# Attention stage of a layer: probability transposes as 64-row halves, loops written out, SiLU by tanh

### What is the reference?

```python
ll = jnp.where(cm, einsum('bhnqd,bhnkd->bhnqk', qw, kw) * scale, NEG)   # 128 local keys
lg = jnp.where(gmask, einsum('bhsd,bhgd->bhsg', q, kg) * scale, NEG)    # 32 global keys
attn = softmax(concatenate([ll, lg], -1))
o = einsum('bhnqk,bhnkd->bhnqd', a_loc, vw) + einsum('bhsg,bhgd->bhsd', a_glob, vg)
s = xn + einsum('bse,ed->bsd', o, w_out)
return x + s * silu(ffn(xn))
```

### Which lines change?

A full 128-row transpose of a probability tile becomes two transposes of 64 rows. The upper and the lower rows go to two different PSUM banks, and a move then copies a bank of up to eight such halves. The five turns of a step (windows 0 to 3 and the global keys) become three rounds: windows 0 and 1, window 2, window 3 with the global keys. The first round lands in the score banks, the other two in the banks used before. DVE makes one of the six moves, ACT five. `settle` puts a no-operation in front of each window's transposes.

SiLU is written as 0.5 f (1 + tanh(f/2)): ACT takes a tanh where it took an exponential, and DVE no longer adds one and takes four reciprocals per batch. The split of `hT` into a high and a low part goes from ACT and DVE to POOL, into a second buffer; the copy of the global mask goes from DVE to POOL. The hardware loops over the batches are written out on all engines.

```diff
-            pT = sb("pT", [P, W, HG, P])
-            pTg = sb("pTg", [P, S])
+            pT = sb("pT", [P, W + 1, HG, P])
+            pTg = pT[:, W, :, :].rearrange("p w q -> p (w q)")
+            hTs2 = [hTs, sb("hTs1", [D, 2, S], F32R)]
...
+            RUNS = ((0, 1), (2,), (W - 1, W))
+            turn_banks = ((sx[0], sy[0]), xb, xb)
...
+            def turned_to(k, h):
+                u, n = RUNS[k][0], len(RUNS[k])
+                return pT[:, u:u + n, :, h * HP:(h + 1) * HP].rearrange("p u c q -> p (u c) q")
...
                 def scores(b, g, v):
                     if v == 0:
                         pe.wait_ge(a_evac, i * USES + 4)
                         pe.wait_ge(kg_ready, i + 1)
+                        wait_turned(pe, 0, i)
...
-                def turn(b, g, some, beside_project):
+                def turn(b, g, k):
                     i = b * G + g
-                    for u in some:
...
-                            t = pe.transpose(o[:, c * P:(c + 1) * P], src, ident[:])
-                        t.then_inc(turn_done, 1)
+                    if k == 0:
+                        pe.wait_ge(sy_read, i * W + 3)
+                    elif k == 1:
+                        if i == B * G - 1:
+                            wait_turned(pe, 2, i)
                         else:
+                            pe.wait_ge(a_evac, (i + 1) * USES + 2)
+                    else:
+                        wait_turned(pe, 1, i + 1)
+                    for n, u in enumerate(RUNS[k]):
+                        if u < W:
+                            pe.wait_ge(prob_ready, i * W + u + 1)
+                        settle(pe)
+                        for c in range(HG):
+                            for h in range(2):
+                                rows = slice(h * HP, (h + 1) * HP)
...
+                                t = pe.transpose(turn_banks[k][h][:, (n * HG + c) * HP:(n * HG + c + 1) * HP], src,
+                                                 ident[rows, rows])
...
-                with pe.Fori(1, B - 1) as b:
+                for b in range(1, B - 1):
...
+                def turned_high(b, g):
+                    dve.wait_ge(turn_done[0][1], b * G + g + 1)
+                    dve.tensor_copy(turned_to(0, 1), turned_from(0, 1)).then_inc(turn_evac[0][1], 1)
...
-                        dve.tensor_scalar(ef[:], ef[:], 1.0, None, ALU.add).then_inc(sf_ready, 1)
-                        dve.reciprocal(ef[:, part, :], ef[:, part, :]).then_inc(inv_ready, 1)
-                        dve.tensor_tensor(ff, ff, ef[:], ALU.mult).then_inc(silu_ready, 1)
+                        dve.scalar_tensor_tensor(ff, ef[:], 1.0, ff, ALU.add, ALU.mult).then_inc(silu_ready, 1)
...
-                    act.activation(ef[:], ff, ACT.Exp, scale=-1.0).then_inc(ef_ready, 1)
+                    act.activation(ef[:], ff, ACT.Tanh, scale=0.5).then_inc(ef_ready, 1)
...
# ACT, at the end of a step
-                    save_turned(b, g, (0, 1, 2))
+                    save_turned(b, g, 0, 0)
+                    if g == 0 and not first:
+                        tanh_part(b - 1)
+                    for h in range(2):
+                        save_turned(b, g, 1, h)
...
# POOL, after the second of the four divisions of a step
+                        if w == 1 and not last:
+                            if g in (1, 2):
+                                split_ahead(b + 1, g - 1)
+                            if g == G - 1:
+                                next_mask(b, g)
```

More of the change, by code:

```diff
@@ L1141, in stage3 @@
             sx, sy, xb, ob = bank[0:4:2], bank[1:4:2], bank[4:6], bank[6:8]
-            last_bank = (sx[0], sy[0])
+            last_bank = (sx[1], sy[1])
             USES = 6
-            TURNS = W + 1
+            RUNS = ((0, 1), (2,), (W - 1, W))
+            turn_banks = ((sx[0], sy[0]), xb, xb)
             a_done, a_evac, kg_ready, vgbd_ready = (sem(n) for n in
@@ L1150, in stage3 @@
             exp_done, rec_ready, prob_ready = (sem(n) for n in ("exp_done", "rec_ready", "prob_ready"))
-            turn_done, turn_evac, pv_done, o_evac = (sem(n) for n in ("turn_done", "turn_evac", "pv_done", "o_evac"))
+            turn_done = [[sem(f"turn{k}_done{h}") for h in range(2)] for k in range(len(RUNS))]
+            turn_evac = [[sem(f"turn{k}_evac{h}") for h in range(2)] for k in range(len(RUNS))]
+            pv_done, o_evac = sem("pv_done"), sem("o_evac")
             out_done, out_read, mask_set = sem("out_done"), sem("out_read"), sem("mask_set")
@@ L1154, in stage3 @@
             vg_done, vg_saved, e2_ready, wc = sem("vg_done"), sem("vg_saved"), sem("e2_ready"), sem("wc")
-            g_added, sf_ready, inv_ready, silu_ready = sem("g_added"), sem("sf_ready"), sem("inv_ready"), sem("silu_ready")
+            g_added, silu_ready = sem("g_added"), sem("silu_ready")
             prod_ready = sem("prod_ready")
@@ L1158, in stage3, with wait_turned, turned_from @@
             xf_loaded = sem("xf_loaded")
+            def wait_turned(eng, k, n):
+                for h in range(2):
+                    wait(eng, turn_evac[k][h], n)
+            def turned_to(k, h):
+                u, n = RUNS[k][0], len(RUNS[k])
+                return pT[:, u:u + n, :, h * HP:(h + 1) * HP].rearrange("p u c q -> p (u c) q")
+            def turned_from(k, h):
+                return turn_banks[k][h][:, 0:len(RUNS[k]) * HG * HP].rearrange("p (m q) -> p m q", q=HP)
             def project_bank(m, beside_output):
@@ L1180, in _ @@
                 load(0)
-                with sp.Fori(0, B - 1) as b:
+                for b in range(B - 1):
                     finish(b)
@@ L1200, in project @@
                         if m == 0:
-                            wait(pe, turn_evac, (i - 1) * TURNS)
+                            wait_turned(pe, 2, i - 1)
                         elif m in (2, 3):
@@ L1213, in project @@
                             t = product(pe, o[:], [w2[:, k, blk * P:(blk + 1) * P] for k in range(2)],
-                                        [hTs[:, k, :] for k in range(2)])
+                                        [hTs2[b % 2][:, k, :] for k in range(2)])
                         else:
@@ L1218, in project @@
                                 t = product(pe, o[:, w * HG * HD:(w + 1) * HG * HD],
-                                            [hTs[:, k, u * P:(u + 1) * P] for k in range(2)],
+                                            [hTs2[b % 2][:, k, u * P:(u + 1) * P] for k in range(2)],
                                             [wv2[:, k, g * HG * HD:(g + 1) * HG * HD] for k in range(2)])
@@ L1257, in values_local @@
                     for w in range(W):
-                        pe.wait_ge(turn_evac, i * TURNS + w + 1)
+                        wait_turned(pe, (0, 0, 1, 2)[w], i + 1)
                         for p in range(2):
@@ L1268, in values_global @@
                     i, par = b * G + g, g % 2
-                    pe.wait_ge(turn_evac, i * TURNS + TURNS)
+                    wait_turned(pe, 2, i + 1)
                     pe.wait_ge(vgbd_ready, i + 1)
@@ L1274, in values_global @@
                                   skip_group_check=True).then_inc(pv_done, 1)
-                def turn(b, g, some, beside_project):
+                def turn(b, g, k):
                     i = b * G + g
-                    for u in some:
[L1280 to L1283, removed]
-                        else:
[L1285 to L1293, removed]
-                            t = pe.transpose(o[:, c * P:(c + 1) * P], src, ident[:])
-                        t.then_inc(turn_done, 1)
+                    if k == 0:
[3 more added lines that the diff above has]
+                            wait_turned(pe, 2, i)
+                        else:
+                            pe.wait_ge(a_evac, (i + 1) * USES + 2)
[8 more added lines that the diff above has]
+                                rows = slice(h * HP, (h + 1) * HP)
+                                if u < W:
+                                    src = prob[rows, u, c, :]
+                                else:
+                                    src = probg[rows, c, :, :].rearrange("p c s -> p (c s)")
+                                t = pe.transpose(turn_banks[k][h][:, (n * HG + c) * HP:(n * HG + c + 1) * HP], src,
+                                                 ident[rows, rows])
+                                if n == len(RUNS[k]) - 1 and c == HG - 1:
+                                    t.then_inc(turn_done[k][h], 1)
@@ L1333, in step @@
                     if before_it:
-                        turn(*before_it, (3, 4), True)
+                        turn(*before_it, 2)
                         values_local(*before_it)
@@ L1340, in step @@
                         project(*after_it, (0, 1, 2, 3))
-                    turn(b, g, (0,), after_it)
+                    turn(b, g, 0)
                     if last and g == G - 1:
@@ L1344, in step @@
                     if beside:
[L1345 to L1348, removed]
```

(86 more changed lines are left out.)

### Where does the old version spend its time?

The page is one execution under the profiler, slowest core; times in us unless marked ns, Lnnn a source line. Parts: engine busy times, 40 slices in busy tenths (PEclk is TensorE's granted clock), DMA queues, the critical chain, the costliest instruction groups (busy, mean ns, idle before and its releaser), DMA issues.

```text
span 766.7 us, 21675 instructions
## 1 busy us (share of the span) xinstructions
PE 724.6 (95%) x7106; PEld 619.5 (81%) x7106; DVE 518.7 (68%) x2109; ACT 441.2 (58%) x1467; POOL 437.3 (57%) x581
## 2 busy tenths in 40 slices
PE   3999999998999998899999999999999999999996
PEld 2888888887999987678877887887887887888875
DVE  5986777653444442777598597598598598598684
ACT  3233333323334324588597587588588588588683
POOL 4585555546223330387577577577577586587572
PEclk9999999998999999999999999999999999999999
DMA  8930000003043311000001001001001001001001
GB/s 187 292 113 29 21 25 25 28 28 107 15 139 105 122 32 49 2 22 9 12 13 38 10 11 36 10 11 36 10 11 36 10 14 33 10 18 29 12 20 42
DMA packets 44589, 33.93 MB, mean 44 GB/s; under 512 B 4704, under 2 KB 39520, under 8 KB 44512
## 3 DMA queue, kind: packets, MB, share of 16 engines
q1 hardware_dynamic: 39552, 23.48, 11.0%
q0 software_dynamic: 4096, 8.40, 3.8%
q10 hardware_dynamic: 864, 1.18, 0.6%
HBM read 20.98 MB, written 12.06 MB: 43 GB/s over the span
## 4 chain that ended last, share of the span: by engine, by line
PE 43%; DVE 7%; issue 5%; POOL 3%; ACT 1%; DVEq 0%; POOLq 0%; ACTq 0%
PE bank L1294 7%; PE bank L1305 7%; PE bank L1262 6%; PE bank L180 5%; PE bank L182 4%; PE bank L181 4%; PE bank L1244 4%; PE bank L1238 3%; PE bank L1272 3%; DVE sm L1394 2%; POOL prob L1623 1%; ACT ex L1539 1%; DVE kT L1414 1%; DVE qT L1412 1%; DVE late L1431 1%
## 5 line engine op out<-in xcount | busy, mean ns | idle before, releaser
L1539 ACT ACTIVATE ex<-sm,nmx 128x160 f32<-128x160 f32 x512 | 211.5, 420 | 11.7 <-DVE nmx L1394 11.6
L1623 POOL TENSOR_TENSOR prob<-ex,rec 128x512 f32<-128x512 f32 x128 | 133.3, 1041 | 125.9 <-DVE rec L1403 122.8
L1394 DVE CUSTOM_DVE_ANT_0 sm<-bank,maskb 128x160 f32<-128x160 f32 x512 | 133.2, 321 | 39.7 <-PE bank L1244 27.5
L1557 ACT ACTIVATE pT<-bank 128x512 f32<-128x512 f32 x128 | 73.0, 591 | 97.1 <-PE bank L1294 97.1
L632 ACT ACTIVATE sil<-bank 128x512 f32<-128x512 f32 x64 | 38.3, 598 | 109.6 <-PE bank L182 107.2
L1539 ACT ACTIVATION_READ_ACCUMULATOR ex<-sm,nmx 128x1 f32 x512 | 99.0, 193 | 0.0
L348 POOL DMA_INDIRECT xg_dram<-xn_all,dest_all x64 | 65.1, 1017 | 29.9 <-issue 16.8
L1294 PE MATMUL bank<-ident,prob 128*128 128x128 f32 x512 | 74.9, 277 | 2.3 <-POOL probg L1623 2.0
L1632 POOL DMA_INDIRECT g_st<-eo_dram,gd x64 | 62.6, 978 | 21.0 <-issue 12.7
L672 PEld LDWEIGHTS bank<-wsd,acts 128*128 128x128 f32 x512 | 66.3, 191 | 10.2 <-DVE acts L527 5.6
L527 DVE TENSOR_TENSOR acts<-sil,bank 128x512 f32<-128x512 f32 x64 | 43.5, 686 | 41.2 <-PE bank L182 34.0
(11 more groups left out here) (229 smaller groups left out, 1788.6 us busy)
## 6 DMA issues: line engine op xcount, KB each, us to landing
xg_dram<-zeros SPq DMA_DIRECT2D x1, 2560.0 KB, 10.8
xgr<-xg_dram SPq DMA_DIRECT2D x8, 320.0 KB, 3.5
eo_dram<-late SPq DMA_DIRECT2D x8, 320.0 KB, 2.8
wge<-in_L_ffn_rg SPq DMA_DIRECT2D x8, 256.0 KB, 3.8
wue<-in_L_ffn_ru SPq DMA_DIRECT2D x8, 256.0 KB, 4.5
wde<-in_L_ffn_rd SPq DMA_DIRECT2D x8, 256.0 KB, 2.9
xn_all<-in_L_attn_x SPq DMA_DIRECT2D x8, 128.0 KB, 4.0
xg_dram<-xn_all,dest_all POOLq DMA_INDIRECT x64
```

Of the source, the lines that this page charges most:

```text
L1394: t = dve.tensor_tensor_reduce(out=sm[w % 2][:, c0 + c, :], in0=o[:, c * KEYS:(c + 1) * KEYS], in1=maskb[:, w, :], scale=-1.0, scalar=BIG, ...
L1539: t = act.activation(ex[w % 2][:, c, :], sm[w % 2][:, c, :], ACT.Exp, bias=nmx[w % 2][:, c:c + 1], scale=-1.0, accum_out=ssum[w % 2][:, c: ...
L1557: act.activation(dst, o[:], ACT.Copy).then_inc(turn_evac, 1)
L1623: t = pool.tensor_tensor(dst[:, w, :, :], ex[w % 2][:, :, k0:k1], rec[w % 2][:].unsqueeze(2).to_broadcast([P, HG, k1 - k0]), ALU.mult)
```

### How long did it take before?

| what | value |
|---|---|
| median of three runs | 768.41 us (768.17 to 769.22) |
| profiled execution: its own time | 768.58 us |
| profiled execution: span in the trace | 766.7 us |
| PE busy | 724.6 us, 95% of the span |
| DVE busy | 518.7 us, 68% |
| ACT busy | 441.2 us, 58% |
| POOL busy | 437.3 us, 57% |

### What happened to the run time?

Change in run time: -2.7%.

The changed kernel takes 748.53 us (median of four runs, 746.26 to 748.76), the kernel before 768.82 us in the same runs: a ratio of 0.9728, with a 95% interval of 0.9712 to 0.9744. That is faster by 20.3 us. The profiled execution took 748.35 us with a span of 746.6 us.

A forecast was written before the change was run, and what follows sets the result against it. TensorE was taken to bound the attention stage. 26 us from transposes net of no-operations plus about 4 us from loops and DVE make 30, to 738 us; 3 us taken off for ACT gives 741, range 727 to 763.

The forecast's parts named there:

- the halves: Transposes in each attention step: paired halves cut 2.33 us to about 1.2, net 0.8 us a step, some 26 us.
- the no-operations give back some 0.3 us a step: In front of five transpose groups of each step: no-operations lose some 0.3 us, by estimate.
- the loops and the relief of DVE: Attention stage: written-out loops and work taken off DVE win back about 4 us of PE's 5.7 us wait.
- ACT has little slack: ACT between its exponentials and the moves that the next scores wait for: 3 us of gain taken off.
- The rival: Transposes: doubled weight loads set the pace, 2.33 us stay, no-operations add 10 us; about 774 us, slower side 0.12.

### Why was the prediction right, and where its terms were off?

The time before was 768.8 us, 741 us with a range of 727 to 763 was predicted, and 748.5 us was measured. The way and the range hold; the gain was 20.3 us where about 27 were forecast. Its terms were sized wrongly in opposite directions: the largest, the halves, came out 15 us too high, and some 8 us of that were made good by a loop that cost more than thought and by a loss on ACT that did not come. That the time lies well inside the range is in part luck.

**The main cause.** TensorE's stream bounds the attention stage, and about half of the gain comes from shorter transposes in it. With full-row transposes put back and all else kept, the kernel took 759.7 us, so the halves are worth 11.2 us. Most of this, between 8.6 and 10.2 us, comes from the one round of three that follows the score matmuls: with halves there alone the kernel took 749.5 us, with halves in the other two rounds alone 757.2 us. A third of the gain is the hardware loop: with only the loops written out, the kernel before took 761.8 us, 6.9 us less. The rest of the change (work taken off DVE, the regrouped rounds, tanh) makes 2.0 us.

**The forecast that the transposes fall from 2.33 to about 1.2 us, net 0.8 us a step, 26 us.** This is the term that was mis-sized: a middle step fell by 0.44 us, from 11.77 to 11.33, and the halves brought 11.2 us. The pairing itself was forecast rightly: halves start 33 ns apart, 65 ns a pair, where full transposes start 109 ns apart. What the prediction took over from the score matmuls was the speed inside a run of split matmuls, and not what a run costs at its ends. Two of the three rounds follow full-row projections. There the first half starts 0.08 us later behind the projection than a full transpose does, and where a projection comes next as well, the gap behind the round grows from 0.03 to 0.15 us; the two rounds together save 0.08 us. The last round stands between scores of 64*64 (rows and columns of the array that a matmul uses) and values of 128*64. There full transposes already lose at their ends (0.20 us behind the last of them, not 0.03), the halves lose no more than elsewhere, and the round saves 0.39 us.

The Trainium skill, "TensorEngine Tiling (Array Packing)", section "Key Properties", says that a change of tiling mode drains TensorE. The trace agrees in so far as gaps grow where the form changes: by 0.08 us in front of a round and 0.12 us behind it where 128*128 projections and halves meet, and behind full transposes from 0.03 us before a projection to 0.20 us before the 64*64 scores or the 128*64 values. That it is a drain, the trace does not show.

**The forecast that the no-operations give back some 0.3 us a step.** No row of the kernel before has such a price, and no run shows it: full rows with them took 759.5 us and without them 759.7, and the changed kernel with three per step in place of five took 748.5 us, as with five. A loss of 0.2 us was there (the transposes take 0.64 us less on the chain of a step, the step 0.44 us less), but it lies where halves meet work of another form.

**The forecast of about 4 us from the loops and the relief of DVE.** Too small: 6.9 us from the loops and 2.0 us from all that is left of the change beside the halves. DVE stood idle 2.0 to 2.5 us at each of the five jumps back. PE's direct wait for it of 5.7 us was taken as all the harm; 3.1 us of that, the wait at the start of the stage, is still there afterwards, so it was no part of the loop's price, and the other 2.6 us are less than half of it. A better measure was in the steps: those with g = 0 took 20.0 to 20.5 us inside the loop and 19.3 us in its first pass, which comes before any jump back. Over five passes that is 4.3 us; most of the rest of the 6.9 lies in the steps with g = 3, which fell from about 12.5 to 12.1 us with the loops written out.

**The forecast that ACT has little slack, 3 us off.** No trace shows such a loss: PE was busy for 59.9 of 60 us in the middle of the stage, so no move of ACT held it up there.

**The rival, that twice as many weight loads set the pace, 774 us.** It did not come about. The weight loads of the first round (timeline: start us, us, operation):

```profile
703.57 0.58 PEld L1321 LDWEIGHTS bank<-ident,prob 64*128 64x128 f32 x16 [0.36 <-issue]
```

A single one lasts 0.139 us, so the 16 start (0.58 - 0.139) / 15 = 29 ns apart, and the matmuls, 33 ns apart, run about as fast.

The Trainium skill, "TensorE: Matmul & The Clock Gate", section "LDWEIGHTS (loading the stationary operand)", gives a load as its columns divided by 1.2 in ns, whatever the rows: 107 ns for these, an estimate, or 53 ns between starts, an estimate too, if two row halves load side by side and the loads of one half follow each other. The 29 ns of the trace are below either, and the measurement decides.

**The tail.** The last step, which the prediction did not mention, lost 1.8 us against the kernel before. The last output projection took 7.25 us for 48 matmuls, where with full rows put back it took 5.52. Busy time of the changed kernel in three stretches of its last step:

```profile
717.56:725.93 8.37, 6.62 (x137) 4.94 (x133) 5.56 (x36) 7.25 (x29) 5.94 (x9) 1.00 0.22 54
725.93:733.11 7.18, 7.18 (x51) 7.06 (x48) 2.32 (x5) 2.51 (x11) 4.65 (x5) 0.76 0.12 34
733.11:746.60 13.49, 6.46 (x77) 4.90 (x76) 3.15 (x7) 3.35 (x7) 0.00 (x0) 0.89 0.08 19
```

The granted clock is 0.76 in the stretch of the projection, so part of it ran at the lower of the two levels: from 726.69 to 730.10 us it was 0.50, and half speed for 3.4 us costs, by estimate, 1.7 us, as much as the projection lost. Ahead of it PE had stood idle for 0.52 and 1.23 us, waiting for POOL's probabilities. The kernel with full rows had such gaps as well (0.19 and 0.91 us) and held 1.00 in the same projection; so did the one with halves in the last round alone (0.53 and 1.06 us), where it took 5.52 us too. The kernel with three no-operations a step had one gap of 2.17 us, and its projection took 7.25 us again. One of the changed kernel's four executions took 746.26 us with a mean clock of 0.991, the others 748.35 us and more with 0.986 or 0.987. What decides it is open. It also accounts for halves in the last round alone coming within 1.0 us of the changed kernel: their steps are 0.08 us longer, 2.6 us in 32 steps, and their projection is 1.7 us shorter.

### What carries over to other kernels?

In this kernel, splitting a full-row transpose into two row halves paid where its neighbours had another form than full rows already (0.39 us in the round between scores and values); behind full-row projections most of what is gained inside a short run was lost at its ends (0.08 us for two rounds). Price such a change over the neighbours, from settled work before to settled work behind, not from the distances inside a run. And compare the first pass of a hardware loop with the later ones: here the difference showed 4.3 of the 6.9 us that the loop cost, on an engine that seemed saturated.

### What was not expected of the hardware?

- A no-operation that takes the wait in front of a group of full-row transposes cost nothing that can be measured: 759.47 us with five per step, 759.74 us with none.
- A jump back of the hardware loop kept DVE idle for 2.0 to 2.5 us. With the loops of the attention stage written out on all engines and nothing else changed, the kernel took 6.9 us less.
- Tanh cost about as much as the exponential that it replaces (631 ns against 623), and no more table loads. Groups of ACT in the changed kernel (busy us, mean ns, idle before):

```profile
L1563 ACT ACTIVATE ef<-late 128x512 f32<-128x512 f32 x8 | 5.0, 631 | 1.9 <-DVE late L1454 1.9
...
L1585 ACT ACT_TABLE_LOAD x1 | 1.3, 1283 | 0.8 <-PEq L1700 0.8
```

The attention stage has one table load, at its start, in both kernels. The Trainium skill, "ScalarE: Activation LUTs", section "Table sets: the hidden batching unit", lists tanh in the same set as exp; the trace agrees.
